# Sine product of rotary embedding on GpSimd: one instruction of 128x512 with reversed halves in place of two of 128x256

**Profile.** The page is one execution under the profiler, slowest core; times in us unless marked ns, Lnnn a source line. Parts: engine busy times, 40 slices in busy tenths (PEclk is TensorE's granted clock), DMA queues, the critical chain, the costliest instruction groups (busy, mean ns, idle before and its releaser), DMA issues. The chain is left out here.

```text
span 793.6 us, 19721 instructions; the slowest of 8 cores (785.3 to 793.6 us)
## 1 busy us (share of the span) xinstructions
PE 695.0 (88%) x7717; PEld 493.2 (62%) x7765; DVE 574.8 (72%) x1174; ACT 527.4 (66%) x1167; POOL 398.8 (50%) x517
## 2 busy tenths in 40 slices
PE   6878999899989898998999899668899886999973
PEld 4763677577667765775676667446666663455751
DVE  3558996898799679969996997245489448687165
ACT  3325877787778678777877788459388458576632
POOL 2606874585568457836864675069440097212000
PEclk9798999999999999999999999877999597799997
DMA  7402010114014110501050110030200010500000
GB/s 226 151 14 69 2 49 2 48 43 149 1 49 121 70 43 7 189 3 47 2 189 2 48 50 2 5 103 2 87 1 2 0 57 17 116 18 7 8 2 13
DMA packets 19405, 39.91 MB, mean 50 GB/s; under 512 B 6888, under 2 KB 13032, under 8 KB 17136
## 3 DMA queue, kind: packets, MB, share of 16 engines
q1 hardware_dynamic: 19312, 38.64, 16.8%
HBM read 24.21 MB, written 0.26 MB: 31 GB/s over the span
## 5 line engine op out<-in xcount | busy, mean ns | idle before, releaser
L1026 POOL TENSOR_TENSOR wb_work<-wb_work,wb_tab 128x256 f32<-128x256 f32 x192 | 163.1, 873 | 49.1 <-DVE wb_work L952 48.4
L773 PE MATMUL bank<-wb_w_qkv,wb_ysh 128*128 128x512 f32 x192 | 100.8, 613 | 3.7 <-DVE wb_ysh L1096 3.6
L1031 POOL TENSOR_TENSOR wb_work<-wb_work 128x512 f32<-128x512 f32 x48 | 61.2, 1274 | 49.4 <-DVE wb_work L960 47.6
L1037 POOL TENSOR_TENSOR wb_pr<-wb_pr,wb_den 128x512 f32<-128x512 f32 x48 | 54.2, 1130 | 54.4 <-DVE wb_den L982 54.4
L952 DVE SCALAR_TENSOR_TENSOR wb_work<-wb_rn,bank 128x512 f32<-128x512 f32 x96 | 65.5, 682 | 11.1 <-ACT wb_rn L878 10.5
L946 DVE TENSOR_REDUCE wb_ss<-wb_work 128x8 f32<-128x512 f32 x96 | 64.5, 677 | 11.1 <-ACT wb_work L872 11.1
L960 DVE TENSOR_TENSOR wb_work<-wb_work,wb_tab 128x512 f32<-128x512 f32 x96 | 72.3, 753 | 0.4
L807 PE MATMUL bank<-wb_kt,wb_qt 64*32 64x64 f32 x3072 | 53.5, 219 | 21.6 <-ACT wb_kt L886 12.7
L872 ACT ACTIVATE wb_work<-bank 128x512 f32<-128x512 f32 x96 | 56.3, 593 | 22.8 <-PE bank L773 22.0
L909 ACT ACTIVATE wb_pt<-bank 64x512 f32<-64x512 f32 x96 | 56.7, 591 | 14.4 <-PE bank L815 13.5
L779 PE MATMUL bank<-ident,wb_work 128*128 128x128 f32 x384 | 61.3, 283 | 3.1 <-DVE wb_work L965 3.0
(11 more groups left out here) (461 smaller groups left out, 1682.0 us busy)
## 6 DMA issues: line engine op xcount, KB each, us to landing
wb_w_qkv<-in_L_ffn_Wqkv SPq DMA_DIRECT2D x6, 1536.0 KB, 9.4
wb_vs<-wb_v SPq DMA_DIRECT2D x12, 768.0 KB, 5.2
wb_w_o<-in_wb_wo SPq DMA_DIRECT2D x6, 512.0 KB, 9.8
sk_operands<-sk_PQ SPq DMA_DIRECT2D x4, 512.0 KB, 7.4
wb_w<-in_L_ffn_W SPq DMA_DIRECT2D x6, 341.0 KB, 10.0
wb_vs<-wb_v SPq DMA_DIRECT2D x12, 128.0 KB, 5.6
wb_w<-in_wb_w SPq DMA_DIRECT2D x6, 192.0 KB, 10.0
nh_k_heads<-nh_k SPq DMA_DIRECT2D x56, 16.0 KB, 1.8
```

Source lines behind the costliest of these rows:

```text
L773: e.matmul(self.B[n % 2][:, :], self.ysh[:, 128 * t:128 * t + 128], w.w_qkv[:, l % 2, f:f + 512], start=True, stop=True).then_inc(self.qk. ...
L1026: a = e.tensor_tensor(rb[:, :, o:o + 32], hat[:, :, s:s + 32], tab[:, l % 2, 2 * j + 1, t:t + 1, o:o + 32].to_broadcast([128, 8, 32]), ALU ...
L1031: e.tensor_tensor(ra, ra, rb, ALU.add).then_inc(self.rotated[0].sem, 1)
```

**Timings so far.**

| | before |
|---|---|
| time, median of 3 runs | 798.28 us (795.15 to 799.32) |
| profiled execution: its own time | 795.42 us |
| its span, slowest core | 793.6 us (cores 785.3 to 793.6) |
| busy over the span: TensorE matmul, VectorE, ScalarE, GpSimd | 88%, 72%, 66%, 50% |
| from 390 to 460 us (70 us of the windowed block) | TensorE 65.88, VectorE 60.04, ScalarE 54.50, GpSimd 44.72 us busy; granted clock 1.00 |
| sine product (L1026), first and last start | 63.1 and 484.3 us |
| sine product, shortest, median and longest | 716, 732 and 1236 ns |

**Reference program.**

```python
def rotate_half(x):
    x1, x2 = jnp.split(x, 2, -1)
    return jnp.concatenate([-x2, x1], -1)

def attn_layer(x, Wqkv, qs, ksc, Wo):
    q, k, v = jnp.split(x @ Wqkv, 3, -1)          # 16 heads of 64 each
    q = l2norm(q) * qs
    k = l2norm(k) * ksc
    q = q * cos * scale + rotate_half(q) * sin * scale
    k = k * cos * inv + rotate_half(k) * sin * inv
    out = local_attention(q, k, v)                # windows of 32, each sees itself and the one before
    return out @ Wo
```

**Patch.** The loop over the two halves of a head, each a GpSimd product of 128 partitions x 8 heads x 32, becomes one product of 128 x 8 x 2 x 32, whose first operand is read with the index of the half running backwards (second half, then first).

```diff
-                for o, s in ((0, 32), (32, 0)):
-                    a = e.tensor_tensor(rb[:, :, o:o + 32], hat[:, :, s:s + 32], tab[:, l % 2, 2 * j + 1, t:t + 1, o:o + 32].to_broadcast([128, 8, 32]), ALU.mult)
-                a.then_inc(self.sin_part.sem, 1)
+                parts = lambda x: x.rearrange("p h (a d) -> p h a d", a=2)
+                e.tensor_tensor(parts(rb), parts(hat)[:, :, ::-1, :], parts(tab[:, l % 2, 2 * j + 1, t:t + 1, :]).to_broadcast([128, 8, 2, 32]), ALU.mult).then_inc(self.sin_part.sem, 1)
```

**After the run.** Run time went up by 0.56%.

| | before | changed |
|---|---|---|
| time, median of 20 runs each | 796.92 us | 802.33 us |
| ratio, 95% interval | | 1.0056 (1.004 to 1.0073) |
| profiled execution: its own time | 795.42 us | 802.69 us |
| its span, slowest core (range of the cores) | 793.6 us (785.3 to 793.6) | 800.9 us (794.6 to 800.9) |
| first of the windowed block's two closing sums (one a stream) starts, mean of the 8 cores | 508.8 us | 517.3 us |

The kernel is slower, by 0.56%, or 4.5 us of 796.9. (The ratio leaves out the executions in which one die had a lower clock, four of the twenty of the changed kernel, without which its median is 801.29 us.) All of it arises in the windowed block: between the two profiled executions its first closing sum starts 7.0 us later on the slowest core and 8.5 us later on the mean of the cores, and the rest of the program is as long as before.

What follows compares the result with a forecast made beforehand. TensorE was taken to bound the windowed block, with GpSimd mostly waiting. Of GpSimd's 41 us saving, only about 2 us at the softmax scaling was to return: 798.3 - 2 gives about 796.5 us, range 791.5 to 802.

Steps and rivals of the forecast that it cites:

- TensorE bounds the block, and GpSimd mostly waits for VectorE: Windowed block's six layers: TensorE has 65.9 us of work in 70 us, VectorE 60 us, GpSimd only 45 us, mostly waiting.
- A merged instruction runs at the rate of its neighbours and GpSimd saves 41 us: Sine products on GpSimd: one 128x512 instruction at the q sum's 1.27 us replaces 1.75 us a part, saving 41 us.
- Little of it lies on the path: Windowed block: VectorE waits for the sine product once, 0.2 us, TensorE once for a q sum, 0.7 us; only scaling holds TensorE.
- About 2 us return at the softmax scaling: TensorE's waits for GpSimd's softmax scaling, 4.4 us at weight loads and 2.1 us at transposes: about a third returns, 2 us.
- The way to the slower side: GpSimd's merged sine product walks at half rate, 2.5 us, delaying sums and scalings: 806 us; slower by over 0.5%, chance 0.13.

**Why the prediction was wrong.**

The kernel was put at 796.5 us, within 0.5% of before, with 802.0 us as the upper end; it took 802.33 us, a ratio of 1.0056 (1.004 to 1.0073), and slower by over 0.5% had been given a chance of 0.13. The forecast was also counted from 798.3 us, the median of three runs, where twenty gave 796.92, so it came to no change at all. What failed is the direction, and the mechanism behind it.

**The main cause.** GpSimd and VectorE shut each other out. In this kernel a VectorE instruction that reads two tensors from SBUF does not advance while one of GpSimd's products or sums, which read SBUF too, is running, and the other way round. One GpSimd instruction of 1.27 us in place of two of 0.72 us keeps VectorE out for longer at a time. VectorE's products with the cosine table went from 72.3 to 81.1 us and its sums of k from 35.5 to 40.1 us, 13.4 us more of standing still that no wait in the trace shows; 37 of these 144 instructions took over 750 ns before and 38 after, so it is the length of a hold that grew and not the number. VectorE is busy 60 of 70 us there and its sum of k gates TensorE's transposes: those weight loads waited 16.5 us for it in place of 9.6, the transposes themselves 5.3 in place of 3.0, and between the profiled executions the block ended 7.0 us later on the slowest core, 8.5 us on the mean of the cores. Three results carry this. Two instructions of 128x256 that read the halves reversed took 796.61 us, ratio 1.0005 (0.9986 to 1.0023). One instruction of 128x512 that reads them in plain order took 802.93 us, ratio 1.0078 (1.0046 to 1.0109). With VectorE's two instructions replaced by reductions with one SBUF input, the kernel with two sine products took 794.92 us and the one with a single sine product 794.28 us: merging then cost nothing, and no VectorE instruction was held.

The Trainium skill, page "SBUF — State Buffer", section "Who interferes with whom", says that a VectorE instruction with two SBUF inputs contends with a GpSimd instruction that reads SBUF, and that on this chip a reduction never contends; by its section "SBUF: two separate sides" whichever starts first keeps the other blocked for the whole of its instruction. The traces agree: the cosine product beside the merged sine product took 1.36 us and ended 0.55 us after it, where one alone takes 0.68, and the reductions stayed at or below 687 ns.

Point by point:

- *TensorE bounds the block, and GpSimd mostly waits for VectorE.* Held. It was read as proof that GpSimd's timing can hardly matter, and that did not follow.
- *A merged instruction runs at the rate of its neighbours and GpSimd saves 41 us.* The rate was right, the size not: unhindered it takes 1.27 us, the mean was 1.43, since VectorE now and then shuts it out. GpSimd saved 26.6 us (163.1 to 136.5), and only half of that, 13.2 us, is work saved by merging, as the two kernels with reductions show (135.6 to 122.4); the rest is less time shut out. The mean of 873 ns before, against a median of 732 and a shortest of 716, was the same sign and was there to be seen: an unhindered pair takes 1.41 us, and the pairs before took 1.70 on average (1.75 only if the overlap of the two records is counted twice).
- *Little of it lies on the path; VectorE waits for the sine product once, for 0.2 us, so the change can only give back time.* This is the step that failed. VectorE was held by GpSimd far more than that, but inside its instructions and not at semaphores. The cosine product's 753 ns mean over a median of 683, and its longest of 1245, said so before the change, on the page and in the trace. The sum had no term for it.
- *About 2 us return at the softmax scaling.* TensorE's waits for it went from 6.5 to 5.7 us, 0.8 us at most, and the loss swamped it. With the contention taken away, 13.2 us less work for GpSimd moved the time by nothing measurable, so the notion that GpSimd's work is off the path was sound.
- *The way to the slower side: the reversed read with three free dimensions at half rate.* The side came true and the mechanism did not: reversed and plain read took 1427 and 1425 ns on average.

What stays open is the exchange rate. The 13.4 us of added standing still cost some 5 us, while taking 10.5 us out of VectorE's two groups in the kernel before brought hardly 1. The places differ in slack: the first cosine product of the second layer grew from 0.83 to 1.36 us and delayed TensorE by nothing, since VectorE had waited 0.58 us behind it anyway, while the waits for the sum of k grew by 6.9 us at weight loads. No run set the places apart. Nor did one keep VectorE's two-input instructions and give GpSimd its shorter time without the longer instruction, so that the whole of the 5 us comes by way of the holds is argued from the waits and from the kernels with reductions, whose VectorE was less busy.

**What to carry to other kernels.**

Before changing the length of a GpSimd instruction, look at what VectorE does in the same moment: if it has two SBUF inputs, the two take turns, and the one that comes second waits until the other's instruction has ended. A fixed cost saved on an engine with slack can be bought with the time of one that others wait for; here a saving of about 0.14 us a part on GpSimd (13.2 us over 96 parts) cost VectorE up to 0.5 us at a time. In the trace, such a hold is no wait: look for a mean well above the median in `min/median/max`, on both engines.

**What the runs showed of the hardware.**

- The blocked instruction's record starts as if it ran: the cosine product is shown as 1.36 us (up to 1.76) and busy, with 0.68 us of work in it. Busy time is thus overstated on both engines, by about 27 us for GpSimd's sine products before (163.1 against 135.6 with the contention taken away).
- Two SBUF tensors in one VectorE instruction are what matters, and neither its size nor its operation: the reduction of 128x512 to 128x512 with one input took 674 ns beside the same GpSimd work that stretched the product, and the softmax's 128x512 subtraction, of the product's own operation but with one input in PSUM, took at most 693 ns.
- Reversing the halves of a head in a 128x8x2x32 read is free on GpSimd: 1427 against 1425 ns.
- Merging two GpSimd products of 128x256 into one of 128x512 saves 0.14 us where nothing holds them: 135.6 us for 96 pairs against 122.4 us for 96 single ones, 1.41 against 1.27 us. The lengths alone (2 x 716 - 1257 = 175 ns, the shortest of each) promise a little more; in the kernel before, the record of the second half starts some 0.04 us before that of the first ends.
